# Another order of the same instructions on POOL, ACT, DVE and PE in a four-layer graph network

## The diff under test

No instruction is added, removed or altered. The lists of steps of POOL, ACT, DVE and PE are written in another order. On POOL the step `p_rstd 3` stands ahead of `f_sum` of the next graph, and three of the four `k_y` stand behind the first `f_h0`. On ACT `f_al` moves behind the exponentials and mixes with `k_out` and `f_own`. On DVE `f_h0` and the incidence tiles `f_HT` come earlier, ahead of `f_x2`, `f_be` ahead of the D sums `f_dn`, `variance 3` ahead of `f_conv1`, and `f_max 3` ahead of `f_mask 2`. On PE a few neighbours change places. The loop bodies follow; where a list starts another step of the ring, its delays are one larger. The unrolled lists `first` and `last` follow the same order and are left out, as are those of PE.

```diff
--- before.py
+++ after.py
@@ -558,35 +558,36 @@
             def turn(b):
                 run_turn(b, G, (
-                    (1, f_h0, 2), (1, f_h0, 3), (1, f_sum, 0), (1, f_sum, 1), (1, f_sum, 2), (2, p_rstd, 3),
-                    (1, f_sum, 3), (1, p_rstd, 1), (1, p_rstd, 2), (3, p_rstd, 4), (0, p_rstd, 0), (1, f_al, 0),
-                    (1, f_al, 1), (1, f_al, 2), (1, f_al, 3), (3, k_y, 0), (3, k_y, 1), (3, k_y, 2), (3, k_y, 3),
-                    (0, f_h0, 0), (0, f_h0, 1),
+                    (2, f_h0, 1), (2, f_h0, 2), (2, f_h0, 3), (3, p_rstd, 3), (2, f_sum, 0), (2, f_sum, 1),
+                    (2, f_sum, 2), (2, f_sum, 3), (2, p_rstd, 1), (2, p_rstd, 2), (4, p_rstd, 4), (1, p_rstd, 0),
+                    (4, k_y, 0), (2, f_al, 0), (2, f_al, 1), (2, f_al, 2), (2, f_al, 3), (1, f_h0, 0), (4, k_y, 1),
+                    (4, k_y, 2), (4, k_y, 3),
                 ))
...
@@ -802,20 +803,20 @@
             def turn(b):
                 run_turn(b, G, (
-                    (2, k_xp, 0), (2, k_xp, 1), (1, f_h1, 0), (1, f_h1, 1), (1, f_h1, 2), (1, f_h1, 3), (1, f_hT, 0),
-                    (1, f_hT, 1), (3, k_h3, 0), (2, k_xc), (3, k_h3, 1), (2, k_xn), (1, f_q, 0), (3, k_h3, 2),
-                    (3, k_h3, 3), (1, f_q, 1), (1, f_exp, 0), (3, k_ax, 0), (1, f_q, 2), (1, f_exp, 1), (3, k_ax, 1),
-                    (1, f_q, 3), (1, f_exp, 2), (1, f_al, 0), (1, f_exp, 3), (1, f_own, 0), (3, k_out, 0),
-                    (3, k_out, 1), (1, f_al, 1), (1, f_al, 2), (1, f_al, 3), (1, f_own, 1), (1, f_own, 2),
-                    (1, f_own, 3), (2, k_unit, 0, 0), (2, k_unit, 0, 1), (0, f_h0, 0), (0, f_h0, 1), (0, f_h0, 2),
-                    (2, k_unit, 1, 0), (1, f_r, 0), (2, k_unit, 1, 1), (1, f_r, 1), (1, f_r, 2), (0, f_h0, 3),
-                    (2, k_keep), (1, f_r, 3), (2, k_unit, 2, 0), (2, k_unit, 2, 1), (2, k_unit, 3, 0),
-                    (2, k_unit, 3, 1), (0, f_m, 0), (0, f_m, 1), (2, k_unit, 4, 0), (0, f_u, 0), (2, k_xh, 0),
-                    (0, f_u, 1), (2, k_unit, 4, 1), (2, k_unit, 5, 0), (0, f_relu, 0), (2, k_unit, 5, 1),
-                    (0, f_relu, 1), (0, f_relu, 2), (0, f_relu, 3), (0, f_zT, 0), (0, f_zT, 1), (0, f_zT, 2),
-                    (0, f_zT, 3), (2, k_unit, 6, 0), (1, k_h2, 0), (1, k_h2, 1), (2, k_unit, 6, 1), (0, f_stat),
-                    (1, k_h2, 2), (1, k_h2, 3), (2, k_unit, 7, 0), (0, f_xw, 0), (2, k_unit, 7, 1), (0, f_xw, 1),
-                    (1, k_hT), (0, f_m2, 0), (0, f_m2, 1), (2, k_xh, 1),
+                    (2, k_hT), (3, k_xh, 1), (2, k_xp, 0), (2, k_xp, 1), (1, f_h1, 0), (1, f_h1, 1), (1, f_h1, 2),
+                    (1, f_h1, 3), (1, f_hT, 0), (1, f_hT, 1), (3, k_h3, 0), (2, k_xc), (3, k_h3, 1), (2, k_xn),
+                    (1, f_q, 0), (3, k_h3, 2), (3, k_h3, 3), (1, f_q, 1), (1, f_exp, 0), (1, f_q, 2), (1, f_exp, 1),
+                    (3, k_ax, 0), (3, k_ax, 1), (1, f_q, 3), (1, f_exp, 2), (1, f_exp, 3), (3, k_out, 0),
+                    (1, f_al, 0), (1, f_al, 1), (3, k_out, 1), (0, f_h0, 0), (1, f_own, 0), (1, f_al, 2),
+                    (1, f_own, 1), (1, f_al, 3), (0, f_h0, 1), (0, f_h0, 2), (2, k_unit, 0, 0), (1, f_own, 2),
+                    (2, k_unit, 0, 1), (1, f_own, 3), (1, f_r, 0), (1, f_r, 1), (0, f_h0, 3), (1, f_r, 2),
+                    (2, k_unit, 1, 0), (2, k_unit, 1, 1), (1, f_r, 3), (2, k_keep), (2, k_unit, 2, 0),
+                    (2, k_unit, 2, 1), (2, k_unit, 3, 0), (2, k_unit, 3, 1), (0, f_m, 0), (0, f_m, 1), (0, f_u, 0),
+                    (0, f_u, 1), (2, k_unit, 4, 0), (2, k_xh, 0), (2, k_unit, 4, 1), (2, k_unit, 5, 0),
+                    (0, f_relu, 0), (0, f_relu, 1), (0, f_relu, 2), (0, f_relu, 3), (2, k_unit, 5, 1), (0, f_zT, 0),
+                    (0, f_zT, 1), (0, f_zT, 2), (0, f_zT, 3), (1, k_h2, 0), (1, k_h2, 1), (1, k_h2, 2),
+                    (2, k_unit, 6, 0), (2, k_unit, 6, 1), (1, k_h2, 3), (0, f_stat), (2, k_unit, 7, 0), (0, f_xw, 0),
+                    (0, f_xw, 1), (2, k_unit, 7, 1), (0, f_m2, 0), (0, f_m2, 1),
                 ))
...
@@ -1285,138 +1286,139 @@
             def turn(b):
                 run_turn(b, G, (
-                    (2, f_mask, 2), (2, f_max, 3), (1, offset, 0), (2, f_mask, 3), (3, k_unit, 0, 0),
-                    (3, k_unit, 0, 1), (1, f_H), (3, k_unit, 1, 0), (3, k_unit, 1, 1), (2, f_sum, 0), (2, f_sum, 1),
-                    (2, f_sum, 2), (2, f_r, 0), (2, f_r, 1), (2, f_r, 2), (3, k_unit, 2, 0), (3, k_unit, 2, 1),
-                    (2, f_sum, 3), (1, f_h0), (3, k_unit, 3, 0), (2, f_r, 3), (3, k_unit, 3, 1), (1, f_HT, 0),
-                    (1, f_HT, 1), (1, f_HT, 2), (2, f_x2, 0), (2, f_x2, 1), (1, f_HT, 3), (1, f_dn, 0), (1, f_be),
-                    (2, bn, 3, 0), (3, k_unit, 4, 0), (1, f_dn, 1), (1, f_m, 0), (3, k_unit, 4, 1), (1, f_m, 1),
-                    (2, bn, 3, 1), (2, bn, 3, 2), (1, f_dn, 2), (1, f_dn, 3), (1, f_u, 0), (1, f_dn2), (1, f_u, 1),
-                    (3, k_unit, 5, 0), (3, k_unit, 5, 1), (1, f_conv1, 0), (2, bn, 3, 3), (1, f_conv1, 1),
-                    (1, bn, 1, 0), (1, f_conv1, 2), (1, f_conv1, 3), (2, variance, 3), (1, bn, 1, 1), (1, bn, 1, 2),
-                    (1, bn, 1, 3), (1, f_zT, 0), (1, f_zT, 1), (1, f_zT, 2), (1, variance, 1), (3, k_unit, 6, 0),
-                    (1, f_zT, 3), (2, offset, 3), (1, f_stat), (3, k_unit, 6, 1), (0, bn, 0, 0), (0, bn, 0, 1),
-                    (3, k_unit, 7, 0), (3, k_unit, 7, 1), (0, bn, 0, 2), (1, f_xw, 0), (0, bn, 0, 3), (1, f_xw, 1),
-                    (1, f_m2, 0), (1, f_m2, 1), (3, k_outT, 0), (2, k_hT), (3, k_outT, 1), (3, bn, 4, 0),
-                    (1, f_y, 0), (1, f_y, 1), (1, bn, 2, 0), (1, bn, 2, 1), (1, bn, 2, 2), (1, bn, 2, 3),
-                    (1, variance, 2), (3, bn, 4, 1), (3, bn, 4, 2), (3, bn, 4, 3), (1, offset, 2), (0, variance, 0),
-                    (3, variance, 4), (3, offset, 4), (2, k_split, 0), (1, f_hT, 0), (1, f_hT, 1), (2, k_xc),
-                    (3, k_mask), (2, k_split, 1), (1, f_q, 0), (1, f_q, 1), (1, f_max, 0), (1, f_q, 2), (3, k_ax, 0),
-                    (1, f_mask, 0), (1, f_max, 1), (3, k_ax, 1), (1, f_q, 3), (1, f_mask, 1), (1, f_max, 2),
+                    (2, f_sum, 0), (2, f_sum, 1), (2, f_sum, 2), (2, f_r, 0), (2, f_r, 1), (2, f_r, 2),
+                    (3, k_unit, 2, 0), (3, k_unit, 2, 1), (1, f_h0), (2, f_sum, 3), (1, f_HT, 0), (2, f_r, 3),
+                    (1, f_HT, 1), (3, k_unit, 3, 0), (3, k_unit, 3, 1), (1, f_HT, 2), (1, f_HT, 3), (2, f_x2, 0),
+                    (2, f_x2, 1), (1, f_be), (1, f_dn, 0), (2, bn, 3, 0), (1, f_dn, 1), (3, k_unit, 4, 0),
+                    (1, f_m, 0), (3, k_unit, 4, 1), (1, f_m, 1), (2, bn, 3, 1), (2, bn, 3, 2), (1, f_dn, 2),
+                    (1, f_dn, 3), (1, f_u, 0), (2, bn, 3, 3), (1, f_u, 1), (1, f_dn2), (3, k_unit, 5, 0),
+                    (2, variance, 3), (1, f_conv1, 0), (3, k_unit, 5, 1), (1, f_conv1, 1), (1, f_conv1, 2),
+                    (1, f_conv1, 3), (1, bn, 1, 0), (1, bn, 1, 1), (1, bn, 1, 2), (1, bn, 1, 3), (1, f_zT, 0),
+                    (1, f_zT, 1), (1, variance, 1), (2, offset, 3), (1, f_zT, 2), (1, f_zT, 3), (1, f_stat),
+                    (3, k_unit, 6, 0), (3, k_unit, 6, 1), (3, k_unit, 7, 0), (3, k_unit, 7, 1), (0, bn, 0, 0),
+                    (1, f_xw, 0), (3, k_outT, 0), (1, f_xw, 1), (1, f_m2, 0), (0, bn, 0, 1), (0, bn, 0, 2),
+                    (1, f_m2, 1), (2, k_hT), (0, bn, 0, 3), (3, k_outT, 1), (3, bn, 4, 0), (1, f_y, 0), (1, f_y, 1),
+                    (1, bn, 2, 0), (1, bn, 2, 1), (1, bn, 2, 2), (1, bn, 2, 3), (1, variance, 2), (3, bn, 4, 1),
+                    (3, bn, 4, 2), (3, bn, 4, 3), (1, offset, 2), (3, variance, 4), (3, offset, 4), (0, variance, 0),
+                    (2, k_split, 0), (1, f_hT, 0), (1, f_hT, 1), (2, k_xc), (2, k_split, 1), (1, f_q, 0),
+                    (1, f_q, 1), (1, f_max, 0), (1, f_q, 2), (3, k_ax, 0), (1, f_mask, 0), (0, offset, 0),
+                    (1, f_max, 1), (3, k_ax, 1), (1, f_q, 3), (1, f_mask, 1), (3, k_mask), (1, f_max, 2),
+                    (1, f_max, 3), (1, f_mask, 2), (1, f_mask, 3), (2, k_unit, 0, 0), (2, k_unit, 0, 1), (0, f_H),
+                    (2, k_unit, 1, 0), (2, k_unit, 1, 1),
                 ))
...
@@ -1778,12 +1780,12 @@
                 run_turn(b, G, (
                     (0, f_m, 0), (0, f_m, 1), (0, f_u, 0), (0, f_u, 1), (2, k_scores, 5), (0, f_conv1, 0),
                     (0, f_conv1, 1), (0, f_conv1, 2), (0, f_conv1, 3), (2, k_attend, 4), (2, k_scores, 6),
-                    (0, f_zT, 0), (0, f_zT, 1), (0, f_zT, 2), (2, k_attend, 5), (0, f_zT, 3), (0, f_xw, 0),
-                    (0, f_xw, 1), (0, f_stat), (2, k_scores, 7), (2, k_attend, 6), (0, f_xw, 2), (0, f_xw, 3),
-                    (1, k_hT), (2, k_outT, 0), (0, f_m2, 0), (0, f_m2, 1), (2, k_attend, 7), (0, f_y, 0),
+                    (0, f_zT, 0), (0, f_zT, 1), (2, k_attend, 5), (0, f_zT, 2), (0, f_zT, 3), (0, f_xw, 0),
```

(121 more changed lines are left out.)

269 lines of the change are left out of this document (83 added, 186 removed).

## The computation

```python
for g in range(16):                       # x[g]: 512x256, adj[g]: 512x512
    # layer 0: two hypergraph convolutions, H = (adj != 0)
    h = relu(ln(x)); H = adj != 0; w = adj[0]
    D = H @ w; B = H.sum(0)               # D sums, hyperedge sizes
    conv = lambda h, W, b: (H @ ((H.T @ (h @ W.T)) / B[:, None])) / D[:, None] + b
    x = x + conv(layer_norm(relu(conv(h, W1, b1))), W2, b2) + h
    # layer 1: attention-weighted diffusion, three hops
    h = relu(ln(x)); Xw = h @ Wv + bv
    e = leaky_relu((Xw @ aw[:256])[None, :] + (Xw @ aw[256:])[:, None] + ab)
    A = adj * exp(e); T = A / A.sum(-1)
    x = x + relu(h @ Wk[0] + T @ h @ Wk[1] + T @ T @ h @ Wk[2] + bk)
    # layer 2: 8 heads of 32, attn = tanh(adj * (Xc Xp^T)), out = relu(attn Xp)
    h = relu(ln(x)); Xp = h @ Wp + bp; Xc = Xp @ C^T
    x = x + relu(concat_heads(tanh(adj * (Xc @ Xp.T)) @ Xp))
    # layer 3
    h = relu(ln(x)); x = x + relu(adj @ h @ K) * (h.sum(-1) > 0)
```

## Baseline

| | |
|---|---|
| median of 3 runs | 1531.65 us (1530.27 to 1531.85) |
| the profiled execution: time, span | 1528.07 us, 1526.0 us |
| PE busy | 1435.0 us (94%) |
| DVE busy | 1224.4 us (80%) |
| ACT busy | 915.9 us (60%) |
| POOL busy | 375.3 us (25%) |
| granted clock of PE, mean | 0.994 of full speed |
| one turn of the loop in its middle | 89.6 us |

### One profiled run, no edit

How to read it: one execution, slowest core, us unless ns; L and a number is a source line. 1 busy time by engine, 2 the same in 40 slices (tenths; PEclk the granted TensorE clock), 3 DMA queues, 4 the chain that set the end, 5 groups by cost and what they waited for, 6 DMA issues and landing times.

```text
span 1526.0 us, 27522 instructions
## 1 busy us (share of the span) xinstructions
PE 1435.0 (94%) x9926; PEld 1069.8 (70%) x9926; DVE 1224.4 (80%) x2768; ACT 915.9 (60%) x1597; POOL 375.3 (25%) x408
## 2 busy tenths in 40 slices
...
DMA packets 67016, 108.96 MB, mean 71 GB/s; under 512 B 4560, under 2 KB 23568, under 8 KB 66960
## 3 DMA queue, kind: packets, MB, share of 16 engines
...
## 4 chain that ended last, share of the span: by engine, by line
PE 33%; DVE 30%; issue 24%; DMA 6%; ACT 5%; POOL 2%; DVEq 0%; ACTq 0%; POOLq 0%; SPq 0%
PE ring_f L1427 19%; PE ring_b L1427 8%; DVE att L1259 7%; DMA adj_n<-in_adj 6%; DVE bns L1008 3%; DVE m L1051 3%; DVE rows L1184 2%; DVE rows L1131 2%; POOL rstd L527 2%; PE pv_acc L1725 2%; ACT hf L620 2%; PE ring_b L1709 2%; DVE rows L1178 1%; DVE inc_t L1075 1%; DVE own_s L1217 1%
## 5 line engine op out<-in xcount | busy, mean ns | idle before, releaser
L1259 DVE TENSOR_TENSOR att<-ring_b,at 128x1024 f32<-128x1024 f32 x256 | 304.3, 1215 | 42.0 <-PE ring_b L1709 41.7
L772 ACT ACTIVATE att<-att 128x1024 f32<-128x1024 f32 x256 | 265.0, 1054 | 59.1 <-DVE att L1259 57.7
L527 POOL TENSOR_TENSOR rstd<-var,mhalf 128x4 f32<-128x4 f32 x80 | 80.9, 1016 | 632.7 <-DVE var L1023 632.7
L1427 PE MATMUL ring_f<-w,uz 128*128 128x256 f32 (+1 forms) x896 | 188.1, 332 | 1.1 <-DVE uz L1051 0.6
L1427 PEld LDWEIGHTS ring_f<-w,uz 128*128 128x128 f32 x896 | 150.2, 190 | 21.4 <-DVE uz L1051 6.1
L551 POOL TENSOR_TENSOR tr_l<-rows,tr_h 128x512 fp32r<-128x512 f32 x64 | 83.9, 1334 | 257.8 <-ACT tr_h L610 257.8
L615 ACT ACTIVATE m<-ring_f,be 128x256 fp32r<-128x256 f32 x128 | 53.7, 471 | 151.6 <-PE ring_f L1427 141.5
L1709 PE MATMUL ring_b<-xc_t,xp_s 32*128 32x512 f32 x1536 | 130.2, 428 | 15.1 <-DVE att L1259 15.1
L1725 PE MATMUL pv_acc<-att,xp_n 128*32 128x512 f32 x1024 | 138.1, 612 | 3.6 <-ACT att L772 3.0
L1709 PEld LDWEIGHTS ring_b<-xc_t,xp_s 32*128 32x128 f32 x1536 | 67.3, 184 | 100.8 <-issue 52.7
L1427 PEld LDWEIGHTS ring_f<-m,inc_n 128*128 128x128 f32 x1024 | 123.7, 189 | 15.6 <-issue 13.1
...
## 6 DMA issues: line engine op xcount, KB each, us to landing
...
```

The costliest lines, as they stand in the source:

```text
L527: pool.tensor_tensor(rstd[k][:], var[k][:], mhalf[:], ALU.pow).then_inc(rstd_made[k].sem, 1)
L772: act.activation(v, v, ACT.Tanh).then_inc(tanh_made.sem, 1)
L1259: dve.tensor_tensor(att[:, u % 2, 2 * half:2 * half + 2], ring_b[half][:], at[:, u % NT].unsqueeze(1).broadcast_to([P, 2, N]), ALU.mult).t ...
L1427: ins = pe.matmul(dst, lhsT, rhs, start=(first and n == 0), stop=(last and n == len(pairs) - 1), skip_group_check=True)
```

## A guess before measuring

PE was taken as the bound, busy 86.50 of 89.60 us a turn, leaving about 3.1 us to win. Of 1.57 us saved on DVE, about 1.0 a turn arrives, 16 us over 16 graphs: 1516 us, range 1496 to 1538.

## Timing with the edit

Faster: a run takes 1.4% less time than it did.

The changed kernel takes 1509.05 us (median of 4 runs, 1507.47 to 1510.73) against 1530.96 us for the kernel before in the same runs: 21.9 us less, a ratio of 0.986 (95% interval 0.9844 to 0.9875). The forecast was 1516 us, between 1496 and 1538.

A forecast was written before the change was run, and what follows sets the result against it.

The forecast's parts named there:

- That a mask and a D sum are stretched by POOL: On DVE: a mask takes 1.76 us beside POOL's subtraction, 0.69 alone; a D sum 1.17 beside its additions, 0.67 alone.
- That 1.57 us of DVE a turn would be saved: On DVE, keeping POOL's subtractions off masks and its additions off D sums saves 1.07 + 0.50 = 1.57 us a turn.
- That both lie on the stretch that carries the end: The 1.07 us mask saving starts the adj_n load earlier; the 0.50 us D sum saving lies in DVE's gapless run.
- That about 1.0 us a turn would arrive, 16 us in all: Some DVE saving turns into waits for nearly full PE; about 1.0 us a turn remains, 16 us over 16 graphs.
- The rival, a later eviction of X2: Incidence tile (0.7 us) delays X2's second eviction, subtractions stretch R's low part 1.07 us: 1546 us; slower had chance 0.22.

## Looking back

### Why the prediction was right, and where its terms were off

In this part, a mask is the product of a tile of adj with its exponentials (`f_mask`), and a D sum is one of the four instructions that make H @ w (`f_dn`); both are 128 x 512 with two inputs in SBUF. The clamp keeps the hyperedge sizes at 1 or more (`f_be`, 128 x 4), f_H makes the incidence tile H from adj_n, and M is the first product of the first convolution.

The main cause: in the kernel before, POOL's subtractions and additions ran beside DVE instructions on tiles in SBUF, and these stood still until POOL was done. Two added waits on POOL, which hold its subtractions until the masks and its additions until the D sums are made, with every list in its old order, took the kernel before from 1531.23 to 1511.94 us: 19.3 of the 21.9 us that the whole change brought. The hold ahead of the subtractions alone brought 14.3 us; how the 19.3 us split between the two holds is less sure than their sum, as the intervals overlap (0.9889 to 0.9922 with the first, 0.9862 to 0.9899 with both). The ratios to before are 0.9881 (0.9862 to 0.9899) with the two waits and 0.986 (0.9844 to 0.9875) with the change, so what the rest of the new order is worth can't be told from nothing.

*That a mask and a D sum are stretched by POOL: right.* A mask took 1.76 us beside a subtraction of POOL that ran 1.29 us, and 0.69 us alone; a D sum 1.17 us beside POOL's additions and 0.67 us alone. The mean mask went from 951 to 760 ns and the mean D sum from 857 to 705 ns. The Trainium skill, page "SBUF — State Buffer", section "Who interferes with whom", says that a DVE instruction with two SBUF inputs contends with a GpSimd (POOL) instruction that reads SBUF, and that the later one of the two waits for the other's end; the trace agrees, the 1.76 us being about the 1.29 us of POOL's instruction and a good part of the mask's own 0.69 us behind it. The same section says that a DVE instruction with at most one SBUF input, outside the two-port modes, does not contend; here two evictions of scores took 2.36 us beside POOL's subtractions, and their group's mean was 1215 ns before and 1218 ns after. The clamp has a single input, in SBUF, and was stretched all the same; no run here shows in which mode it ran.

*That 1.57 us of DVE a turn would be saved: too little.* The sum took 1.07 us for a mask and 0.50 us for one D sum of a turn; a second D sum was stretched as well (0.92 us at 721.99 us in the kernel before). By the groups' busy times over 16 graphs, the masks gave 13.5 us (0.84 us a graph), the D sums 9.9 us (0.62 us) and the clamp of the hyperedge sizes 8.4 us (0.53 us), together 1.99 us a graph; all of DVE's busy time fell by 35.8 us, 2.24 us a graph. The clamp, 128 x 4 elements, was left out of the sum: it took 692 ns before, 170 ns after. In the kernel before it began while an addition of POOL ran and ended with it, at 723.5 us:

```profile
722.84 0.69 DVE L1081 TENSOR_SCALAR cnt<-cnt 128x4 f32<-128x4 f32 x1
```

```profile
722.44 1.07 POOL L542 TENSOR_TENSOR xf<-xf,b_bc 128x256 f32<-128x256 f32 x1
```

*That both lie on the stretch that carries the end: right for the old order.* The last mask starts the load of adj_n, f_H waits for that load, and what stands behind f_H in DVE's list feeds PE. f_H's wait went from 2.22 to 1.17 us in one turn in the middle, and from 19.0 to 10.3 us in ten turns. PE's two waits for DVE in this stretch, 10.4 us for the low part of M and 5.9 us for the eviction of scores in ten turns, are gone. In the new order the D sums weigh less, as the kernel with POOL's additions put back shows below.

*That about 1.0 us a turn would arrive, 16 us in all: too little, because the saving was larger.* In ten turns in the middle a turn went from 89.94 to 88.46 us, 1.48 us less, while DVE's busy time fell by 2.40 us a turn (754.75 to 730.77 us in the ten): 0.62 of it arrived. The forecast let 1.0 of 1.57 us arrive, a share of 0.64, without a row for it; that this share came out near was luck. What didn't arrive is not lost to PE's being full: PE still waits 11.3 us in ten turns, now mostly for parts of h1, the input of layer 1, from ACT (8.8 us).

*The rival, a later eviction of X2 (the result of layer 1) and a stretched low part of R (the second hop's input): it did not come.* PE begins the next graph's first matmuls without a wait, and the mean low part of R went down, from 469 to 433 ns, since the old order had one of its four parts beside POOL's subtractions for h0 already (0.66 us at 714.69 us, while the other three of that turn took 1.09 us together).

The changed kernel with single parts put back shows what each hangs on. With POOL's additions put back beside the D sums it took 1512.33 us, 3.3 us more, though the mean D sum was 858 ns again: PE waited 0.27 us a turn for it. With DVE's old order put back up to the low part of M it took 1517.19 us, 8.1 us more, but not through D sums (mean 697 ns): the new POOL list holds three additions of the last layer behind the low part of h0, ACT waits for them (32.8 us in ten turns, against 18.9 us), and PE for ACT's tanh (4.6 against 0.3 us). With the old place of POOL's subtractions put back on ACT, POOL and DVE it took 1526.03 us, 17.0 us more, but that kernel stretches two masks a turn and not one.
